# The first x columns move to SyncE's queue in front of cond, with a shorter warm-up

**Profile.** How to read it: one execution, slowest core, us unless ns; L and a number is a source line. 1 busy time by engine, 2 the same in 40 slices (tenths; PEclk the granted TensorE clock), 3 DMA queues, 4 the chain that set the end, 5 groups by cost and what they waited for, 6 DMA issues and landing times.

```text
span 213.6 us, 4160 instructions
## 1 busy us (share of the span) xinstructions
PE 209.8 (98%) x1069; PEld 172.0 (81%) x1069; DVE 178.4 (83%) x392; ACT 143.4 (67%) x204; POOL 24.4 (11%) x122
## 2 busy tenths in 40 slices
PE   8999999999999999999999999999999999999994
PEld 3888888788888888888888788888888888878884
DVE  1699999999898939979598877979689795998884
ACT  4369899998657947369476694567753696745631
POOL 1000331002300140001300032000410004000000
PEclk9999999999999999999999999999999999999999
DMA  5992004965496542963449533785229654254565
GB/s 138 364 412 83 2 0 97 287 150 111 98 289 154 152 98 67 253 156 117 98 153 210 141 122 63 252 190 147 62 60 274 151 139 92 69 85 133 175 109 179
DMA packets 75069, 31.69 MB, mean 148 GB/s; under 512 B 64560, under 2 KB 65712, under 8 KB 74928
## 3 DMA queue, kind: packets, MB, share of 16 engines
q1 hardware_dynamic: 74480, 30.88, 54.0%
q10 hardware_dynamic: 576, 0.66, 1.1%
HBM read 19.47 MB, written 12.06 MB: 148 GB/s over the span
## 4 chain that ended last, share of the span: by engine, by line
PE 98%; DVE 0%; issue 0%; POOL 0%; POOLq 0%
PE gate_ps L486 34%; PE val_ps L486 34%; PE y_ps L513 8%; PE gate_ps L431 3%; PE y_ps L431 3%; PE val_ps L431 3%; PE setup_ps L513 2%; PE spare_ps L513 2%; PE setup_ps L486 2%; PE y_ps L418 1%; PE setup_ps L431 1%; PE spare_ps L486 1%; PE spare_ps L431 1%; PE val_ps L599 0%; PE val_ps L584 0%; PE spare_ps L423 0%
## 5 line engine op out<-in xcount | busy, mean ns | idle before, releaser
L617 ACT ACTIVATE gelu<-gate_ps,rs 128x512 f32<-128x512 f32 x58 | 38.8, 676 | 33.4 <-PE gate_ps L486 29.8
L819 DVE TENSOR_TENSOR h<-val_ps,gelu 128x512 f32<-128x512 f32 x57 | 38.8, 680 | 18.1 <-PE val_ps L486 13.3
L626 ACT ACTIVATE h_round<-h,round_bias,quant 128x1024 f32<-128x1024 f32 x28 | 34.9, 1245 | 20.1 <-DVE quant L872 20.0
L486 PE MATMUL val_ps<-up_hi,xs_hi 128*128 128x512 f32 (+1 forms) x108 | 42.7, 395 | 0.0
L486 PE MATMUL gate_ps<-up_hi,xs_hi 128*128 128x512 f32 x108 | 42.0, 389 | 0.0
L486 PE MATMUL gate_ps<-up_hi,xs_lo 128*128 128x512 f32 x108 | 42.0, 389 | 0.0
L486 PE MATMUL gate_ps<-up_lo,xs_hi 128*128 128x512 f32 x108 | 42.0, 389 | 0.0
L486 PE MATMUL val_ps<-up_hi,xs_lo 128*128 128x512 f32 (+1 forms) x108 | 41.9, 388 | 0.0
L486 PE MATMUL val_ps<-up_lo,xs_hi 128*128 128x512 f32 (+1 forms) x108 | 41.9, 388 | 0.0
L636 ACT ACTIVATE h_int<-h_round 128x1024 bf16<-128x1024 f32 x30 | 41.0, 1366 | 0.9
L886 DVE STREAM_TRANSPOSE h_blocks<-h_int 128x512 int32<-128x512 int32 x30 | 33.4, 1112 | 1.3 <-ACT h_int L636 0.9
(11 more groups left out here) (148 smaller groups left out, 251.5 us busy)
## 6 DMA issues: line engine op xcount, KB each, us to landing
block_rows<-h_blocks SPq DMA_DIRECT2D x30, 256.0 KB, 2.2
h_q<-block_rows SPq DMA_DIRECT2D x120, 64.0 KB, 2.6
x_sb<-x_rows SPq DMA_DIRECT2D x8, 512.0 KB, 3.6
xt_sb<-x_cols SPq DMA_DIRECT2D x7, 512.0 KB, 4.6
y_rows<-x_sb SPq DMA_DIRECT2D x14, 256.0 KB, 2.4
up_sb<-up_t SPq DMA_DIRECT2D x3, 512.0 KB, 8.2
down_sb<-down_t SPq DMA_DIRECT2D x1, 1024.0 KB, 11.1
y_rows<-x_sb SPq DMA_DIRECT2D x4, 128.0 KB, 1.8
```

The costliest lines, as they stand in the source:

```text
L486: mm = nc.tensor.matmul(out[:, 0:columns.stop - columns.start], x_part, up_part[:, n, k, columns], start=(m == 0), stop=(m == len(every) - 1))
L617: nc.scalar.activation(gelu[:, gelu_slot(i, j, c), :], pair(i, j, c)[0][:, :], ACT.Gelu, scale=rs[:, j:j + 1]).then_inc(gelu_ready, 1)
L626: nc.scalar.activation(h_round[:, slot, :], h_of(i, j)[:, 0:FF], ACT.Identity, scale=quant[:, j:j + 1], bias=bias[:, :])\
L819: nc.vector.tensor_tensor(rows[:, columns], pair(i, j, c)[1][:, :], gelu[:, gelu_slot(i, j, c), :], ALU.mult)\
```

**Starting point.**

| what | us |
|---|---|
| time, median of 3 runs | 215.45 |
| lowest and highest | 214.71, 215.73 |
| time of the profiled execution | 215.43 |
| its span, first to last instruction | 213.6 |
| TensorE busy | 209.8 (98%) |
| VectorE busy | 178.4 (83%) |
| ScalarE busy | 143.4 (67%) |

**Reference program.**

```python
scale = cond @ norm_w.T + 1.0
ms = jnp.mean(x * x, axis=-1, keepdims=True)
h = x * (scale[:, None, :] * jax.lax.rsqrt(ms + EPS))
u = h @ up_w.T                          # up_w: 2048 x 256
val, gate = jnp.split(u, 2, axis=-1)
h = val * jax.nn.gelu(gate, approximate=False)
hq = h + jax.lax.stop_gradient(act_quant(h) - h)            # 8 bits by row
wq = down_w + jax.lax.stop_gradient(weight_quant(down_w) - down_w)   # -1, 0, 1
y = hq @ wq.T
return y + x
```

**Modification.** The load of the first 256 x columns (k = 0, the first row of tokens) leaves ScalarE's queue and becomes the first issue of SyncE, in front of cond's first piece. ScalarE's queue so begins with the first weight piece. The warm-up ahead of the scale product goes from five long products to four, and the short ones at the end of the warm-up from two to one.

```diff
-WARM_LONG, WARM_SHORT, WARM_LAST = 5, 1, 2
+WARM_LONG, WARM_SHORT, WARM_LAST = 4, 1, 1
...
+            sp.dma_start(xt_sb[:, 0, 0, 0:TOK], x_cols[0, :, 0, 0:TOK]).then_inc(xt_first_loaded[0], 16)
             sp.dma_start(cond_norm_sb[:, COND_FIRST[0]], cond_norm_t[:, COND_FIRST[0]]).then_inc(cond_loaded[0], 16)
             sp.dma_start(cond_norm_sb[:, COND_FIRST[1]], cond_norm_t[:, COND_FIRST[1]]).then_inc(cond_loaded[1], 16)
             sp.dma_start(xt_sb[:, 0, 0, TOK:body_tokens], x_cols[0, :, 0, TOK:body_tokens]).then_inc(xt_first_loaded[1], 16)
...
-            act.dma_start(xt_sb[:, 0, 0, 0:TOK], x_cols[0, :, 0, 0:TOK]).then_inc(xt_first_loaded[0], 16)
             for n, (k, columns) in enumerate(FIRST_PIECES):
                 act.dma_start(up_sb[:, 0, k, columns], up_t[:, 0, k, columns]).then_inc(up_first_loaded[n], 16)
```

**Estimate beforehand.** TensorE was taken to bound the kernel, its start hanging on cond. The sum 215.45 + 0.5 - 0.1 - 0.2 = 215.65 us, with a share of a later switch, gave 215.8 us, range 215.0 to 217.2 us.

**Outcome.** New time over old: 1.0087, so slower.

The changed kernel takes 217.32 us (median of 7 runs, 216.45 to 218.64) against 215.45 us before: the ratio is 1.0087, with a 95% interval of 1.0068 to 1.0105. The profiled execution took 216.89 us, 1.46 us more than the profiled one of before; the rest of the 1.87 us between the medians lies in executions that no trace shows.

A forecast was written before the change was run, and what follows sets the result against it.

The forecast's parts named there:

- two main terms: In the forecast's sum: 0.5 us added for the late first gate_ps product, 0.2 us given back by TensorE's pace.
- The claim that cond ends last: Kernel start: cond lands at about 3.45 us, x at about 3.15 us; the scale product waits for cond.
- the weights had slack: Kernel start: the first up_hi is done at 4.54 us, before the first gate_ps product at 5.04 us.
- The delay of cond: SyncE's queue: an issue of 0.4 to 0.6 us ahead makes cond, scale product and first gate_ps product 0.5 us later.
- only widen their slack: Weight loads at the start: coming earlier, they gain only slack; no cost was counted for this.
- The pace: TensorE's switch to the fast pace keeps its place near 6.9 us, giving back about half of the late 0.5 us.
- The way to the other side: Gap before scale product over 1 us, switch some 3 us later: 217.2 us; chance 0.28 for slower by over 0.5%.
- the prediction's own price: TensorE before its switch to the fast pace: each microsecond at the slow pace costs about 0.5 us.
- The shorter warm-up: Warm-up removed before the scale product becomes idle time; the short one removed behind it gives at most 0.1 us.

**Why the prediction named slower and came out too low.**

The prediction was 215.8 us with a range up to 217.2 us; 217.32 us lies just above it. It put the likeliest time 0.35 us above the kernel before, so the side was right, but it gave 0.66 to a difference within 0.5%, and one of its two main terms had the wrong sign.

**Main cause.** The first real product needs three loads at once, the x columns, cond and the first weights, and there are two queues. cond goes into a small product with the norm weights, the scale product, whose result scales x. Before, the weights stood behind x on one queue and cond headed the other; now cond is second behind x while the weights start at once beside it. So cond reaches TensorE 0.99 us later (scale product at 4.72 instead of 3.73 us), and that costs twice. The first real product starts 0.93 us later (a short warm-up product less behind the scale product gives 0.06 us back); and TensorE, idle for 1.35 us ahead of the scale product, goes on at the pace of 1.2 GHz (512 columns in 0.42 us) until 9.6 instead of 6.8 us, which costs 0.78 us more, so that the first gate products of 512 columns are 1.71 us late (11.13 for 9.42 us), and the end of the span 1.5 us. With the new order of the loads and the full warm-up the kernel took 217.38 us, 1.0104 of before: the order is enough for the whole loss, without the shorter warm-up.

**What bounds the start.** The claim that cond ends last, and not x or the weights, held: the chain of the changed kernel runs through 3.49 us of cond's transfer. That the weights had slack held too; the first high part of the weights is there by about 4.5 us, the first real product starts at 5.97 us.

**The delay of cond, put at 0.5 us, was 0.99 us.** This term of the sum was mis-sized. It counted the issue in front (0.44 us) and left cond's transfer at 2.7 us, but the transfer took 3.5 us (3.3 to 3.5 us in the three kernels with this order of loads). What failed is the step that the earlier weights "only widen their slack": their own slack was real, but under way beside cond they lengthened its transfer. With the weights held until cond had landed, and x still in front of it, cond took 2.2 us and the scale product started at 3.40 us. x in front cost the issue and no more. Just before cond landed, the DMA engines' busy share was 0.27 there and 1.03 in the changed kernel; but it was 1.00 in the kernel before too, where cond took 2.7 us. Nor did the weights alone hold cond: with cond back at the head beside them it took 2.4 us. In these traces it takes both, x ahead and the weights beside. In that last kernel it was x, now second, that reached VectorE 4.9 us after its issue, and the kernel took 218.30 us. The Trainium skill, page "DMA: Bandwidth & Descriptors", section "Issuing engines are not separate DMA queues", says that transfers started by different engines run on the same 16 DMA engines and interleave. The traces agree for cond behind x: 3.5 us with the weights under way on the other queue, 2.2 us without. With cond at the head of its queue they show no such loss (2.4 us).

**The pace, counted as 0.2 us given back, cost 0.78 us.** This step failed outright. The sum let the switch to the fast pace keep its place near 6.9 us, so that more of the products would run fast; it moved to 9.6 us. The way to the other side that the prediction named, a longer gap and a switch some 3 us later at 217.2 us, is the path that was taken (a gap of 1.35 us, a switch 2.8 us later), and it had been given too little weight. That its 217.2 us came so near is partly luck: it had 0.5 us for the late start, which was 0.93 us, and about 1.5 us for the pace (0.5 us for each of 3 us), which was 0.78 us. Of the 2.8 us by which the switch moved, 0.93 us passed before the first real product started; only about 1.9 us more of real work ran slow, which by the prediction's own price is about 0.9 us.

Three kernels show the gap at work. With the new order and the full warm-up TensorE did the same products as before, idled for 0.90 us, and the switch came at 9.5 us. With the idle time of the changed kernel filled by three more warm-up products, the switch was back at 6.5 us though the first product was still at 5.83 us, and the median was 215.77 us (1.0056 of before, all runs taken together). With the old loads and one long warm-up product, TensorE idled for 1.56 us, the first product was not later (4.97 us), and yet the switch came at 8.5 us and the kernel took 215.97 us (1.0036).

The Trainium skill, page "TensorE: Matmul & The Clock Gate", section "What's actually happening", says "the default state is throttled, and activity releases the throttle". The traces agree by the pace: before and after the change the warm-up products of 512 columns follow each other in about 0.42 us, and in every kernel the fast pace comes only later, at 6.5 us at the earliest. In the kernel with the weights held until cond had landed the granted clock shows it as well: after 4.10 us of idle time it was 0.50 until 15.0 us and 0.99 and more from there. With no idle time ahead of the scale product and the first real product the switch came at 6.5 and 6.8 us, with some at 7.7 us or later. But its place doesn't follow the length of the idle time: it was 9.6 us after 1.35 us of it and 8.5 us after 1.56 us.

**The shorter warm-up was taken to be free, since it only turns into idle time.** With the warm-up shortened alone, the first product started 0.25 us earlier, the switch moved from 6.8 to 7.7 us, and the kernel was slower, 216.21 us (1.0050). The trace accounts for little of that: its execution took 215.57 us, 0.14 us more than the profiled one of before. On top of the new order the shorter warm-up added nothing that can be measured (1.0087 with it, 1.0104 without).

**What stays open.** A kernel that started the weights' issues only 0.14 us later had cond take 3.0 us, between 2.2 and 3.5 us; why so small a shift counts that much isn't known, and how the weights lengthen the transfer of a cond that stands behind x, but not of one at the head, isn't shown. The values of cond's transfer with the weights moved, 2.2 and 3.0 us, are of one trace each. In four of its ten runs the kernel with the filled gap took 217.0 to 217.8 us, and the single trace is of the fastest. So filling the gap helped in most executions, not in all, and how much of the 1.87 us between the medians is late start and how much is pace is known only for the profiled executions. What sets the place of the switch, beyond that idle time puts it off, isn't shown; each place is read from one execution, and it may differ between executions of one kernel.

**What to carry to other kernels.**

At the start of a kernel, count the loads that the first product needs together, and the queues: a small load in second place pays the issue ahead of it, and also the transfers that start on the other queue in the meantime (here 0.99 us late where the issue alone is 0.44 us). A load that comes earlier but isn't waited for can take its time from the one that is. Read the time that a load takes from a row with the same loads in front of it, not from where it stood first. And a warm-up should last until the data comes, which helped here in six of ten executions: every change that makes the data later also opens a gap in TensorE's work, and the slow pace after it can cost as much as the delay itself (0.78 beside 0.93 us here).

**What the runs showed of the hardware that was not expected.**

- A warm-up shorter by one long product ahead of the scale product, which left TensorE idle for only 0.17 us, came with a switch to the fast pace about 0.9 us later (7.7 instead of 6.8 us, one trace of each).
- Before and after the change the granted clock in the profile's stretches stood at 1.00 from the start, while warm-up products of 512 columns followed each other at 0.42 us; only the distance between matmuls told the pace. With the weights held until cond had landed, the same slow pace stood at a granted clock of 0.50 (8.9 to 15.0 us).
- cond's transfer of 36 KB took from 2.2 to 3.5 us behind the same 128 KB of x, by what the other queue had under way.
- 128 KB of x columns landed 2.4 us after their issue at the head of a queue, with cond at the head of the other, but were with VectorE only 4.9 us after it one place behind 36 KB of cond, with the weights at the head of the other queue.
